# Feed-forward weights made ternary chunk by chunk inside the feed-forward block, without DRAM scratch

### Which function is being tuned?

```python
# attention: 32 query heads, 8 key/value heads of 128; w = (qw - 8) * scale per group of 128 rows
q, k, v = x @ wq, x @ wk, x @ wv; rope; softmax(q k / sqrt(128), causal) v @ wo
x = layernorm(x + attn)
# cross attention: 8 heads of 64, over channels and positions
qh = softmax(Wq x, axis=-2) * 64 ** -0.5;  kh = softmax(Wk c, axis=-1);  vh = Wv c
out = Wo (context(kh, vh) applied to qh) + bo;  out = out / norm * g * sqrt(64)
x = layernorm(x + out)
# feed-forward: dim 512, hidden 2048
def _bitlinear(x, w, scale):
    w_abs = jnp.abs(w)
    thr = jnp.mean(w_abs) * 0.7                      # one mean over the whole matrix
    wq = jnp.sign(w) * (w_abs > thr).astype(w.dtype) # -1, 0 or 1
    return jnp.einsum('bsd,od->bso', x, wq * scale)
hidden = silu(_bitlinear(x, gate_w, gate_scale)) * _bitlinear(x, up_w, up_scale)
x = layernorm(x + _bitlinear(hidden, down_w, down_scale))
```

### Which lines change?

The attention block now only reads each feed-forward chunk once, for the sum of absolute values; 8 context chunks and 48 sums are spread evenly over steps 16 to 57. The DRAM scratch and its stores and loads are gone. During cross attention the first 8 raw chunks are loaded; VectorE makes 4 of them ternary in the draining slots of that block, and also does the small work on the scale tables there. The other 44 chunks are made ternary in the feed-forward block: two per hidden tile in the first half (gate and up, until all 32 are done), one per hidden tile in the second half (the 16 of down). The down products of both halves are moved behind all gate and up products, with the hidden values of both halves kept. The raw weights go through a ring of 8 buffers.

```diff
-            return [(SUMS + TILES + r, "quantise", r) for r in range(upto(n - QUANT_FROM), upto(n - QUANT_FROM + 1))]
+        if CHUNK_FROM <= n < CHUNK_TO:          # FIRST to STEPS - 6
+            upto = lambda m: m * CHUNKS // (CHUNK_TO - CHUNK_FROM)
+            return [(r, "context", r) if r < TILES else (r, "sum", r - TILES)
+                    for r in range(upto(n - CHUNK_FROM), upto(n - CHUNK_FROM + 1))]
...
+RAW = 8
+EARLY = 4
+FIRST_DOWN = 2 * HT
+def quantise(nc, dve, keep, chunks):
+    raw, below, thr = keep["raw"], keep["below"], keep["thr"]
+    for a in range(chunks.start, chunks.stop, 2):
+        pair = range(a, min(a + 2, chunks.stop))
+        for q in pair:
+            matrix = q % 2 if q < FIRST_DOWN else 2
+            dve.wait_ge(keep["raw_in"][q % RAW], 16 * (q // RAW + 1))
+            reached(dve, keep["raw_used"], q - 1)
+            nc.vector.tensor_scalar(below[:, q % 2, :], raw[:, q % RAW, :], thr[:, 3 + matrix:4 + matrix], None,
+                                    ALU.is_lt).then_inc(keep["below_done"], 1)
+        for q in pair:
+            matrix, j = (q % 2, q // 2) if q < FIRST_DOWN else (2, q - FIRST_DOWN)
+            dve.wait_ge(keep["below_done"], q + 1)
+            nc.vector.scalar_tensor_tensor(out=keep["ternary"][:, matrix, j, :], in0=raw[:, q % RAW, :],
+                                           scalar=thr[:, matrix:matrix + 1], in1=below[:, q % 2, :], op0=ALU.is_gt,
+                                           op1=ALU.subtract).then_inc(keep["raw_used"], 1)
...
 def cross_block(nc, ins, keep, x1_dram):
...
-                for matrix in range(3):
-                    sp.dma_start(ffn_q[:, matrix, i, :].bitcast(I32), q_dram[matrix, i]).then_inc(m["ternary_in"], 16)
...
             tile(0, True, False)
+            for q in range(RAW):
+                sp.dma_start(keep["raw"][:, q, :], ffn_chunk(ins, q)).then_inc(keep["raw_in"][q], 16)
...
+                if isinstance(n, int) and n >= ALL:
+                    ffn_scales(n - ALL)
+                if isinstance(n, int) and n == ALL + 3:
+                    quantise(nc, dve, keep, range(0, EARLY))
...
 def ffn_block(nc, ins, keep, out):
...
         def _(sp):
+            for q in range(RAW, CHUNKS):
+                sp.wait_ge(keep["raw_used"], q - RAW + 1)
+                sp.dma_start(keep["raw"][:, q % RAW, :], ffn_chunk(ins, q)).then_inc(keep["raw_in"][q % RAW], 16)
...
-            def project(w, o, b, j, done):
+            def project(w, o, b, j, done, chunk):
+                if b == 0:
+                    pe.wait_ge(keep["raw_used"], chunk + 1)
...
-                for t in range(BT):
+            for b in range(NB):
+                for t in range(BT):
                     down(b, t)
...
         def _(dve):
-            scales()
             for b in range(NB):
                 for j in range(HT):
+                    if b == 0:
+                        quantise(nc, dve, keep, range(min(EARLY + 2 * j, FIRST_DOWN), min(EARLY + 2 * j + 2, FIRST_DOWN)))
+                    else:
+                        quantise(nc, dve, keep, range(FIRST_DOWN + j, FIRST_DOWN + j + 1))
                     hidden(b * HT + j)
                     if b + 1 < NB and j in turn_after:
                         split_low((b + 1) * KT + turn_after[j])
-                for t in range(BT):
-                    finish(b * BT + t)
+            for n in range(TILES):
+                finish(n)
```

More of the change, by code:

```diff
@@ L81, in prepare_block @@
         w_in = [sem(f"first_w_in{k}") for k in range(KT)]
-        sc_in, const_in, ident_in, x_in, xt_in0, xt_in1, small_in = (sem(s) for s in (
-            "sc_in", "const_in", "ident_in", "x_in", "xt_in0", "xt_in1", "small_in"))
+        sc_in, const_in, ident_in, x_in, xt_in, small_in = (sem(s) for s in (
+            "sc_in", "const_in", "ident_in", "x_in", "first_xt_in", "small_in"))
         cleared, sc_ready, spread, scaled, hi_done, lo_pool, lo_dve = (sem(s) for s in (
@@ L264, in attention_block @@
     PER_STEP = 2 * len(CUTS)
[L266 to L271, removed]
+    CHUNK_FROM, CHUNK_TO = FIRST, STEPS - 6
+    SUMS = 3 * HT
+    CHUNKS = TILES + SUMS
+    PEAKS_AT = FIRST + 8
     def tile_of(n):
@@ L337, in attention_block @@
         ffn_in = sb("ffn_in", [P, HELD, D], F32)
-        below = sb("below", [P, D], BF16)
-        q_out = sb("q_out", [P, 2, D], BF16)
-        abs_sums = sb("abs_sums", [P, 3, 2 * TILES], F32)
+        made_in = sb("made_in", [P, D], F32)
+        abs_sums = sb("abs_sums", [P, 3, HT], F32)
         asum = sb("asum", [P, 3], F32)
-        thr = sb("thr", [P, 6], F32)
+        thr = keep["thr"]
         c_peaks = sb("c_peaks", [P, TILES], F32)
@@ L346, in attention_block @@
         diag = sb("diag3", [3, 3], F32)
-        ring = [*(ffn_in[:, k, :] for k in range(HELD)), q_out[:].rearrange("p h d -> p (h d)").bitcast(F32), z[:]]
+        ring = [*(ffn_in[:, k, :] for k in range(HELD)), made_in[:], z[:]]
         parts = (keep["parts_a"], keep["parts_b"])
@@ L374, in attention_block @@
         ln_chain, y_done, x_folded = sem("ln_chain"), sem("y_done"), sem("x_folded")
[L375 to L379, removed]
+        chunk_used, summed, all_summed, thr_done = (sem(s) for s in (
+            "chunk_used", "summed", "all_summed", "thr_done"))
+        peaked, peaks_turned, diag_done, peaks_spread, factors, wqk_chain, wqk_split = (sem(s) for s in (
+            "peaked3", "peaks_turned", "diag3_done", "peaks_spread", "factors", "wqk_chain", "wqk_split"))
+        cross_in, wqk_in = sem("cross_in"), sem("wqk_in")
         block = ctx.enter_context(nc.Block())
@@ L393, in chunk_in @@
                 reached(sp, chunk_used, s - HELD + 1)
[L394 to L398, removed]
-                sp.dma_start(ffn_in[:, s % HELD, :], columns).then_inc(ffn_sem[s % HELD], 16)
[L401 to L405, removed]
+                columns = rows_of(ins["c_rows"])[r] if kind == "context" else ffn_w[r // HT, r % HT]
+                sp.dma_start(ffn_in[:, s % HELD, :], columns).then_inc(ffn_sem[s % HELD], 16)
             rows_in(0)
@@ L419, in _ @@
             sp.wait_ge(lo_done, PIECES)
-            unstored = None
             for n in range(FIRST, ENGINE_STEPS):
[L422 to L426, removed]
+                for c in chunks_of(n):
+                    chunk_in(*c)
                 if n - 1 in split_at and 2 < split_at[n - 1] < TILES - 1:
@@ L442, in _ @@
             sp.wait_ge(cross_in, 32)
-            for half in range(2):
-                sp.wait_ge(q_stored[half], 16 * 3 * TILES)
         @block.tensor
@@ L576, in chunk @@
                 if kind == "sum":
-                    matrix, at = r // (2 * TILES), r % (2 * TILES)
-                    nc.vector.tensor_reduce(abs_sums[:, matrix, at:at + 1], held, AX.X, ALU.add,
+                    nc.vector.tensor_reduce(abs_sums[:, r // HT, r % HT:r % HT + 1], held, AX.X, ALU.add,
                                             apply_absolute_value=True).then_inc(chunk_used, 1)
-                elif kind == "context":
+                else:
                     nc.vector.tensor_reduce(c_peaks[:, r:r + 1], held, AX.X, ALU.max,
                                             apply_absolute_value=True).then_inc(chunk_used, 1)
[L583 to L594, removed]
             def few(n):
-                if n == CONTEXT_FROM:
-                    dve.wait_ge(chunk_used, SUMS)
+                if n == CHUNK_TO:
+                    dve.wait_ge(chunk_used, CHUNKS)
                     nc.vector.tensor_reduce(asum[:], abs_sums[:], AX.X, ALU.add).then_inc(summed, 1)
-                if n == CONTEXT_FROM + 1:
+                if n == CHUNK_TO + 1:
                     dve.wait_ge(all_summed, 1)
@@ L648, in _ @@
                 made, chunks = pieces_of(n), chunks_of(n)
[L649 removed]
+                soon = 1
                 if n < STEPS:
@@ L831, in _, with ffn_chunk, cross_block @@
                                             ).then_inc(rstd_done, 1)
-def cross_block(nc, ins, keep, x1_dram, q_dram):
+RAW = 8
+EARLY = 4
+SHRINK = 16.0
+FIRST_DOWN = 2 * HT
+def ffn_chunk(ins, q):
+    return ins["ffn_w"][q % 2, q // 2] if q < FIRST_DOWN else ins["ffn_w"][2, q - FIRST_DOWN]
+def quantise(nc, dve, keep, chunks):
[14 more added lines that the diff above has]
+                                           op1=ALU.subtract).then_inc(keep["raw_used"], 1)
+def cross_block(nc, ins, keep, x1_dram):
     ident, wqk_hi, wqk_lo, xf = (keep[k] for k in ("ident", "wqk_hi", "wqk_lo", "xfac"))
-    ffn_q, half_of = keep["ffn_q"], keep["half_of"]
+    half_of = keep["half_of"]
     wq_scale, k_scale, c_inv = xf[:, 0:1], xf[:, 6:7], xf[:, 5:6]
@@ L881, in cross_block @@
         rstd = sb("rstd2", [P, 1], F32)
+        both = sb("both_s", [P, HT], F32)
+        speak = sb("s_peak", [P, 1], F32)
+        smx = sb("s_mx", [1, 1], F32)
+        power = sb("power", [P, 1], F32)
+        inverse = sb("inverse", [P, 1], F32)
         kl = ps("kl", [P, D], F32)
```

(81 more changed lines are left out.)

62 lines of the change are left out of this document (23 added, 39 removed).

### What does the profiler show before the change?

One profiled execution on the slowest core, in us unless ns is written; L12 is line 12 of the kernel. 1 busy time (PEld: TensorE's weight loads), 2 busy tenths in 40 slices (PEclk: granted clock), 3 DMA queues, 4 the chain that ended last, 5 costly groups with the idle time before them and its releaser, 6 DMA issues. The chain is left out here.

```text
span 1058.2 us, 24456 instructions
## 1 busy us (share of the span) xinstructions
PE 953.3 (90%) x9131; PEld 622.7 (59%) x9131; DVE 811.8 (77%) x1486; ACT 497.2 (47%) x1332; POOL 372.4 (35%) x356
## 2 busy tenths in 40 slices
PE   1489999999999999999999679988998977999997
PEld 0366666776777777777676345555555544444443
DVE  5678887789889999999999568898888854444434
ACT  1456555333433343343343268887787753421320
POOL 0578887222222222222222134555554540000000
PEclk9989999999999999999999969999999997999999
DMA  9680000233343232322322131201222100001001
GB/s 353 251 338 2 2 2 22 72 99 123 101 140 112 76 114 67 122 84 69 111 86 72 59 102 60 59 19 68 69 69 69 46 11 1 1 1 40 1 1 40
DMA packets 42661, 82.87 MB, mean 78 GB/s; under 512 B 5600, under 2 KB 14176, under 8 KB 42432
## 3 DMA queue, kind: packets, MB, share of 16 engines
q1 hardware_dynamic: 41072, 80.48, 22.5%
q10 hardware_dynamic: 1488, 1.02, 0.4%
HBM read 70.99 MB, written 10.49 MB: 77 GB/s over the span
## 5 line engine op out<-in xcount | busy, mean ns | idle before, releaser
L470 PE MATMUL pj<-keep_xt_hi,keep_weights 128*128 128x128 f16 x2560 | 234.3, 221 | 9.9 <-DVE by_sin L660 7.2
L470 PE MATMUL pj<-keep_xt_lo,keep_weights 128*128 128x128 f16 x1280 | 224.7, 220 | 0.0
L470 PEld LDWEIGHTS pj<-keep_xt_hi,keep_weights 128*128 128x128 f16 x2560 | 197.7, 98 | 35.7 <-issue 16.5
L767 ACT ACTIVATE probs<-probs,neg_max 128x64 f32<-128x64 f32 x256 | 85.9, 336 | 214.1 <-DVE neg_max L675 214.1
L812 POOL TENSOR_TENSOR rot<-by_cos,by_sin 128x640 f32<-128x640 f32 x64 | 98.6, 1541 | 214.4 <-DVE by_sin L660 214.4
L544 PE MATMUL oacc<-keep_weights,c_hi 128*128 128x512 f16 x512 | 153.5, 382 | 2.5 <-DVE c_lo L692 2.5
L470 PEld LDWEIGHTS pj<-keep_xt_lo,keep_weights 128*128 128x128 f16 x1280 | 126.2, 99 | 0.0
L660 DVE TENSOR_TENSOR by_sin<-pj,keep_sin 64x640 f32<-64x640 f32 x128 | 105.2, 822 | 1.7
L1229 POOL TENSOR_TENSOR p_q<-p_q,q_rcp 128x512 f32<-128x512 f32 x64 | 66.7, 1042 | 99.2 <-DVE q_rcp L1071 97.4
L544 PE MATMUL oacc<-keep_weights,c_lo 128*128 128x512 f16 x256 | 97.5, 381 | 0.0
L544 PEld LDWEIGHTS oacc<-keep_weights,c_hi 128*128 128x128 f16 x512 | 46.7, 98 | 50.2 <-DVE c_lo L692 3.1
(11 more groups left out here) (217 smaller groups left out, 2335.0 us busy)
## 6 DMA issues: line engine op xcount, KB each, us to landing
ffn_in<-in_ffn_w SPq DMA_DIRECT2D x96, 256.0 KB, 3.2
keep_weights<-in_w_int SPq DMA_DIRECT2D x32, 640.0 KB, 16.6
ternary_scratch<-q_out SPq DMA_DIRECT2D x48, 128.0 KB, 1.7
keep_ffn_q<-ternary_scratch SPq DMA_DIRECT2D x24, 256.0 KB, 4.1
keep_weights<-in_x_rows SPq DMA_DIRECT2D x1, 2048.0 KB, 11.3
x_res<-in_x_rows SPq DMA_DIRECT2D x8, 256.0 KB, 2.7
x_scratch<-keep_x_out SPq DMA_DIRECT2D x8, 256.0 KB, 2.1
ffn_in<-in_c_rows SPq DMA_DIRECT2D x8, 256.0 KB, 2.8
```

The source lines that it names most:

```text
L470: last = nc.tensor.matmul(pj[:, at:at + HD], w[:, g, k, at:at + HD], xs[:, k * P:(k + 1) * P], start=(k == 0 and part == 0), stop=(k == KT ...
L767: last = nc.scalar.activation(probs[:, cols], probs[:, cols], ACT.Exp, bias=neg_max[:, h:h + 1], accum_out=psum_row[:, h:h + 1])
```

### What were the times without the change?

| | busy us | share of the span |
|---|---|---|
| PE (TensorE matmul) | 953.3 | 90% |
| DVE (VectorE) | 811.8 | 77% |
| ACT (ScalarE) | 497.2 | 47% |
| POOL (GpSimd) | 372.4 | 35% |
| HBM read / written | 70.99 MB / 10.49 MB | |

### What was expected?

TensorE was taken to set the time on both sides of the change, with added VectorE work on the path in feed-forward's first half. Sum: 1059.4 - 3 + 1 + 17 + 1 = 1075 us, between 1065 and 1085.

### Did it help?

The edit hardly moved the run time (-0.37%).

The changed kernel takes 1057.70 us (median of 18 runs, 1056.14 to 1059.13), the kernel before 1061.87 us in the same comparison (18 runs, 1058.94 to 1063.03). The ratio is 0.9963, with a 95% interval of 0.9956 to 0.9970: 3.9 us faster (0.0037 x 1061.87), where 1075 us and a range of 1065 to 1085 had been forecast. The profiled execution has a span of 1055.8 us, against 1058.2.

What follows compares the result with a forecast made beforehand.

Steps and rivals of the forecast that it cites:

- attention gives back only 3 us: Attention: about 71 us of VectorE work and scratch traffic go, but TensorE's path stays; 3 us of gain.
- The strongest way to the other side: Attention's 30 quantising steps: hidden VectorE stalls, each step 0.7 us shorter, 21 us in all, about 1054; faster: chance 0.07.
- the first half of feed-forward ends 17 us later: Feed-forward, first half: VectorE needs about 74 us where TensorE needed about 51; buffering recovers some, leaving 17 us.
- A hidden tile with two chunks: Feed-forward, first half: VectorE needs 5.1 us per hidden tile against TensorE's 3.46.
- the comparison, priced at 0.73 us: Feed-forward: one of two VectorE operations a chunk, 0.75 and 0.73 us, counted as 2 x 1.48 = 2.97 per tile.
- the second half costs 1 us: Feed-forward, second half: one chunk gives 3.6 to 3.7 us against 3.46, mostly absorbed by buffers; 1 us.
- the four early chunks 1 us: Cross attention: 6 us of chunk work in draining slots, where TensorE's attend product runs; 1 us charged.
- moving the down products nothing: Feed-forward: moving the down products costs nothing.

### Why was the prediction wrong?

**Forecast: attention gives back only 3 us, because TensorE reads as busy there in 51.55 to 53.00 of every 53 us. This is the step that failed.** Attention became 10 us shorter: 5.2 us in steps 18 to 34 and 4.8 us in steps 34 to 63. This is the main cause of the measured gain of 3.9 us: VectorE's side work for the feed-forward weights had made the 64 steps of attention longer, and putting it back made them longer again. With the sums of the changed kernel crowded again into 16 steps the kernel took 1062.43 us, about 5 us more than the changed kernel (2.5 us more in its trace, from the start of step 18 to cross attention); with the two ternary operations of 48 chunks put back on VectorE besides, on data already in SBUF, it took 1068.52 us, 5.7 us more again, and the last 30 steps went from 7.94 to 8.12 us each. With their loads and stores put back instead, it took 1062.04 us, no more than with the crowded sums alone, so the missing traffic of those steps was worth nothing that shows.

For the ternary operations the cause is VectorE's own work, as their data lay in SBUF. For the sums only the crowding is shown as the cause: part of its cost can be VectorE's waits for the loads of the chunks, which were 6.6 us in the crowded stretch before, 4.2 us with the sums crowded again and 2.7 us in the changed kernel. The two were not separated.

**The reading behind that step.** TensorE's busy time could not show the stall. In the stretch from 450 to 503 us it reads 53.00 of 53 us both with 36.79 us of VectorE work at 7.94 us a step and with 49.77 us at 8.12 us a step: the modelled length of a matmul reaches across short gaps (in feed-forward a matmul is recorded as 0.38 us long, while eight of them take 1.73 us). The Trainium skill (Perfetto Trace Analysis, Identifying the Most-Contended Engine) says that matmul busy share is a bad measure of how near TensorE is to its limit, because matmuls are pipelined; this case's traces agree, with those two equal readings. Averages hid the rest. VectorE's 49.45 of 53 us left 7% free on average, but the work came in lumps: a step with two chunks and a residual took 8.66 us where 7.93 is TensorE's own pace, the longest took 9.0 to 10.0 us, and the shorter ones behind them, about one in eight at 6.9 us, won back only part: eight steps took 64.47 us where TensorE's own pace makes 63.41. In the changed kernel a long step of 8.53 us was followed by one of 7.33, which won all of it back. Spreading the sums evenly removed lumps, as removing work did.

**The strongest way to the other side, as the forecast named it, had this mechanism with too large a size.** It said that the busy record hides VectorE stalls and put them at 0.7 us in each of 30 steps, 21 us in all. Its mechanism is what the run with the ternary operations put back shows, and all ways to a faster kernel together had been given 7 chances in 100; the stall was 0.17 us a step there (8.11 - 7.94), and as much again came from the sums, which the forecast had not priced at all. Its time was also added up wrongly: 21 us in place of the 3 us make 1057.4 us, not 1054, which counts them on top of the 3. That 1057.4 lies beside the measured 1057.70 is luck, since attention gave 10 us and feed-forward cost 6.

**Forecast: the first half of feed-forward ends 17 us later. The mechanism was right, the size was not.** VectorE does set the pace there, but the first half ended 6.0 us later, and TensorE waited 4.8 us for ternary weights. A hidden tile with two chunks cost VectorE 4.16 us instead of 5.1. Half of the difference is the comparison, priced at 0.73 us from its mean in attention. That mean mixed two cases: of the 48 comparisons before, 21 took 0.47 to 0.49 us, 20 took 1.01 or 1.02 and seven lay between. All 27 longer ones began while a GpSimd operation had 0.27 us or more to go, and each ended 0.28 or 0.29 us behind that operation. In the kernel before, GpSimd's timeline and then VectorE's:

```profile
479.52 1.54 POOL L812 TENSOR_TENSOR rot<-by_cos,by_sin 128x640 f32<-128x640 f32 x1 [4.47 <-DVE by_sin L660]
```

```profile
480.32 1.01 DVE L588 TENSOR_SCALAR below<-ffn_in,thr 128x512 bf16<-128x512 f32 x1
481.37 0.75 DVE L592 SCALAR_TENSOR_TENSOR q_out<-ffn_in,thr,below 128x512 bf16<-128x512 f32 x1
...
483.76 0.48 DVE L588 TENSOR_SCALAR below<-ffn_in,thr 128x512 bf16<-128x512 f32 x1
```

In the two halves of feed-forward GpSimd is idle, and the 44 comparisons of the changed kernel there took 0.48 us each. With GpSimd made to add tiles through the first half, the comparison rose to 1.76 us and its partner, the second of the two ternary operations, from 0.75 to 2.02, and the kernel took 1091.41 us. The Trainium skill (SBUF — State Buffer, Who interferes with whom) states that VectorE and GpSimd share a pair of SBUF ports as an exclusive lock, which a VectorE operation in a two-port mode, or one with two SBUF inputs, has to get. The lengthened partner, which reads two SBUF tensors, agrees with it, and so does the comparison if it ran in a two-port mode, which no run shows. The low half, which also reads two SBUF tensors, agrees with it by making GpSimd wait: it stayed at 0.69 us, as it always came 0.04 or 0.05 us before the end of an addition, and the addition behind it took 1.97 us where one by itself takes 1.53.

The other half of the difference is that VectorE's recorded durations overlap: two comparisons of 0.48 us end 0.88 us after the first begins, two partners of 0.75 after 1.41, so a sum of means is too long. There are five such overlaps of 0.08 to 0.09 us in a hidden tile, 0.42 us in all. From VectorE's timeline of the changed kernel:

```profile
911.06 0.69 DVE L1398 TENSOR_TENSOR h_lo<-h,h_hi 128x512 f16<-128x512 f32 x1 [0.69 <-ACT h_hi L1448]
911.67 0.88 DVE L814 TENSOR_SCALAR keep_below<-keep_raw,keep_thr 128x512 bf16<-128x512 f32 x2
912.46 1.41 DVE L819 SCALAR_TENSOR_TENSOR keep_ternary<-keep_raw,keep_thr,keep_below 128x512 bf16<-128x512 f32 x2
913.78 0.74 DVE L1394 SCALAR_TENSOR_TENSOR h<-up_ps,keep_up_s,silu 128x512 f32<-128x512 f32 x1
```

The slower pace also took effect late: with 4.16 instead of 5.1 us a tile, the four early chunks and the double buffers let TensorE run unhindered for its first 28.8 us (875.39 to 904.21).

**Forecast: the second half costs 1 us, the four early chunks 1 us, moving the down products nothing.** These held within 1 us. The second half kept its length (51.8 us from its first up to its last, before and after): from 935.38 us on the chain that ended last is TensorE alone. The cross attention block with its early chunks grew by 0.6 us.

Together the forecast was -3 + 1 + 17 + 1 = +16 us; the traces gave -10.1 + 0.6 + 6.0 = -3.5, and the timed runs -3.9. Seven us of the miss lie in attention and twelve in feed-forward.

### What carries over to other kernels?

Read the pace of a pipelined loop from the start-to-start times of one operation per step, not from TensorE's busy time; steps that differ in length with the side work in them, beside an engine that never rests in the long ones, show what paces them. Side work on a nearly full engine is best spread so that no step exceeds the pace of the leading engine, since the steps behind a lump win it back only as far as they have room: here eight steps took 64.47 us instead of 63.41 although VectorE was 7% free on average. Before moving an operation to another stage, look at its shortest and longest duration and at who runs beside the long ones: its mean belongs to the stage it was measured in.

### What did the runs show of the hardware?

In attention before the change, a VectorE comparison, 0.48 us long elsewhere, that began while a GpSimd operation had 0.27 us or more to go ended 0.28 or 0.29 us behind that operation (27 of 27, up to 1.02 us long). A continuous stream of GpSimd additions (1.75 us each) stretched a 0.48 us VectorE comparison to 1.76 us and a 0.75 us operation on two SBUF inputs to 2.02 us, and so more than doubled the time of a hidden tile, from 4.16 to about 9.3 us. The two engines took turns there: the comparison ended 0.28 us and the other operation 0.55 us behind the addition that it had met, and every addition that met a VectorE operation of these kinds ended 1.39 or 1.40 us behind it. A product with one input in PSUM ran inside an addition and kept its 0.74 us. The low half, with two SBUF inputs, kept its 0.69 us because it began just as an addition ended; the next addition then took 1.97 us instead of 1.53.

In that run TensorE, with gaps of several us in each hidden tile, was granted less clock, 0.77 and 0.80 of full speed on average in the first two stretches (the columns are stretch, busy time and count of PE, PEld, DVE, ACT and POOL, then PEclk, DMA share and GB/s). Between 901.45 and 904.01 us its matmuls began 0.43 us apart, from 904.33 on 0.21, so it moved between its two levels, 1.2 and 2.4 GHz. It was back at 1.00 once the gaps were down to 1.15 us:

```profile
870.00:900.00 30.00, 21.36 (x84) 10.40 (x84) 24.48 (x24) 6.77 (x10) 27.45 (x17) 0.77 0.24 70
900.00:935.00 35.00, 20.77 (x68) 7.74 (x68) 32.22 (x25) 5.31 (x9) 33.51 (x20) 0.80 0.22 60
...
950.00:1000.00 50.00, 46.47 (x216) 20.59 (x215) 39.35 (x65) 18.56 (x32) 0.00 (x0) 1.00 0.31 95
```

In the changed kernel, with gaps of 1.15 us at most, it kept 1.00 from 900 to 1050 us.
